# Another order of work in two attention phases, and the causal mask of one maximum pass moved from TensorE to VectorE

**Profiler page.** One profiled execution on the slowest core, in us unless ns is written; L12 is line 12 of the kernel. 1 busy time (PEld: TensorE's weight loads), 2 busy tenths in 40 slices (PEclk: granted clock), 3 DMA queues, 4 the chain that ended last, 5 costly groups with the idle time before them and its releaser, 6 DMA issues. The chain is left out here.

```text
span 3758.9 us, 50585 instructions
## 1 busy us (share of the span) xinstructions
PE 3388.9 (90%) x18956; PEld 2271.8 (60%) x18956; DVE 2195.6 (58%) x4225; ACT 1402.9 (37%) x2586; POOL 1019.0 (27%) x1470
## 2 busy tenths in 40 slices
PE   6999999999996999999999995988999999987772
PEld 4555555555543888888888884555555555543661
DVE  3555455455452657767658654655766666654258
ACT  2453443443432323323233222443544554443112
POOL 2121121121112213213123113433333333321035
PEclk9999999999998999999999997989999999998686
DMA  8345454444423212213214104554554453531322
GB/s 149 60 83 101 71 90 102 69 77 102 62 26 129 79 45 101 90 36 114 76 46 143 45 14 127 87 84 60 113 89 75 96 88 58 107 51 46 123 90 90
DMA packets 180900, 309.41 MB, mean 82 GB/s; under 512 B 16177, under 2 KB 66609, under 8 KB 174513
## 3 DMA queue, kind: packets, MB, share of 16 engines
q1 hardware_dynamic: 178608, 305.64, 37.4%
q10 hardware_dynamic: 2048, 0.53, 0.1%
HBM read 146.20 MB, written 58.72 MB: 55 GB/s over the span
## 5 line engine op out<-in xcount | busy, mean ns | idle before, releaser
L762 DVE TENSOR_REDUCE a_nmax<-a_s 128x1 f32<-128x512 f32 (+3 forms) x1536 | 806.8, 553 | 773.3 <-PE a_s L862 393.2
L721 ACT ACTIVATE a_PT<-a_st 128x512 f32<-128x512 f32 (+3 forms) x1536 | 701.5, 489 | 779.8 <-PE a_st L883 756.1
L883 PE MATMUL a_st<-a_q_stack,a_k_stack 97*128 97x512 f32 (+3 forms) x1536 | 551.5, 402 | 76.8 <-DMA a_q_stack<-a_nmax_T 67.8
L642 POOL TENSOR_SCALAR_AFFINE_SELECT a_PT<-a_PT 128x128 f32<-128x128 f32 x1024 | 308.7, 308 | 1052.0 <-ACT a_PT L721 1041.0
L859 PE MATMUL a_s<-a_k_stack,a_q_stack 96*128 96x512 f32 (+3 forms) x1536 | 548.0, 395 | 31.5 <-DVE a_nmax L762 27.2
L883 PEld LDWEIGHTS a_st<-a_q_stack,a_k_stack 97*128 97x128 f32 x1536 | 276.6, 197 | 298.1 <-issue 134.9
L859 PEld LDWEIGHTS a_s<-a_k_stack,a_q_stack 96*128 96x128 f32 x1536 | 295.0, 197 | 162.1 <-DVE a_nmax L762 70.4
L899 PE MATMUL a_O<-a_PT,a_V 128*32 128x512 f32 (+3 forms) x3072 | 331.9, 504 | 5.2 <-POOL a_PT L642 4.4
L899 PE MATMUL a_SUM<-a_PT,ones 128*32 128x512 f32 (+3 forms) x3072 | 319.9, 488 | 0.0
L814 PE MATMUL a_p<-a_x_hi,a_w_hi 128*128 128x512 f32 x768 | 246.4, 421 | 64.6 <-DVE a_x_lo L736 55.9
L1142 ACT ACTIVATE f_silu_gate<-f_gate 128x512 f32<-128x512 f32 x128 | 76.5, 597 | 477.3 <-PE f_up L1300 477.3
(11 more groups left out here) (170 smaller groups left out, 5401.4 us busy)
## 6 DMA issues: line engine op xcount, KB each, us to landing
a_q_stack<-a_hi SPq DMA_DIRECT2D x128, 256.0 KB, 5.8
a_k_stack<-a_hi SPq DMA_DIRECT2D x128, 256.0 KB, 5.8
a_w_raw<-in_wqkv SPq DMA_DIRECT2D x96, 256.0 KB, 3.9
a_q_stack<-a_lo SPq DMA_DIRECT2D x64, 256.0 KB, 7.1
a_k_stack<-a_lo SPq DMA_DIRECT2D x64, 256.0 KB, 7.3
s_x<-a_xn SPq DMA_DIRECT2D x64, 256.0 KB, 3.3
f_part_raw<-in_wg SPq DMA_DIRECT2D x16, 1024.0 KB, 4.9
f_part_raw<-in_wu SPq DMA_DIRECT2D x16, 1024.0 KB, 4.9
```

What stands on the lines that cost most here:

```text
L642: pool.affine_select(out=diag, in_=diag, compare_op=ALU.is_ge, fill=0.0, base=0, pattern=[[1, P]], channel_multiplier=-1).then_inc(cut_don ...
L721: act.activation(PT[:, u % 8, 0:width], st_bank[u % 2][:, 0:width], ACT.Exp).then_inc(exp_done, 1)
L762: dve.tensor_reduce(dst, s_bank[u % 2][:, 0:width], AX.X, ALU.max, negate=True).then_inc(max_done, 1)
L883: pe.matmul(st_bank[u % 2][:, 0:(h + 1) * HS - q0], KS[n % 2][0:97, kt // 4, j, kt % 4 * P:(kt % 4 + 1) * P], QS[n % 2][0:97, h, j, q0 - h ...
```

**Old kernel.**

| | first attention phase | second attention phase |
|---|---|---|
| stretch read | 400 to 700 us | 2500 to 2800 us |
| TensorE busy (matmul) | 291.43 us | 282.27 us |
| TensorE weight loads | 168.19 us | 165.73 us |
| VectorE busy | 158.11 us | 191.89 us |
| ScalarE busy | 130.14 us | 145.11 us |
| GpSimd busy | 61.25 us | 109.22 us |
| granted clock | 0.98 | 0.95 |

**Reference program.**

```python
qkv = jnp.einsum('bsh,oh->bso', hidden_states, w_qkv)       # second layer: + Wqkv_b, then rotary
scores = jnp.einsum('bhqd,bhkd->bhqk', q, k) * scale
scores = jnp.where(causal, scores, jnp.finfo(scores.dtype).min)
probs = jax.nn.softmax(scores, axis=-1)
attn = jnp.einsum('bhqk,bhkd->bhqd', probs, v)
return jnp.einsum('bsh,oh->bso', attn, w_o)                 # first layer only
```

**Modification.** The plan gets new places, one set for each phase (`PLACES[rope]`), a longer estimate for the row of maxima (`ROW`, 4.5 us after `nT` where 2.6 us stood), other estimates of single costs, and on TensorE a preference for staying among the float32 products or among the others (`near`), with 0.1 us reckoned for each change between them. These act on both attention phases. In the first one (`own_mask`) the matmul of the mask is left out; GpSimd writes once a mask of 128 x 512 (zeros, and -1e30 above the diagonal in the last 128 columns), and for diagonal tiles VectorE adds mask and scores, negates and takes the minimum in one instruction, with the sums themselves written to a bfloat16 tile that nothing reads.

```diff
+PLACES = {
+    False: dict(
+        chunks=(-0.107, 0.131, 0.296, 0.403), v=(0.433, 0.76), last_chunks=(0.036, 0.159, 0.353, 0.57), last_v=(0.447, 0.486), tile_0=3.518,
+        tile_4=3.998, tile_step=0.104, st=((0.077, 0.42), (0.436, 0.866)), pv=0.02, s=(-0.003, 0.48, 0.51, 0.86), long=0.051, same=0.024, norm=-7.678,
+        lo=0.046, vb=-0.337, w=-1.614, x=-1.229),
+    True: dict(
+        chunks=(-0.033, -0.089, 0.256, 0.42), v=(0.469, 0.709), last_chunks=(-0.121, 0.062, 0.35, 0.527), last_v=(0.441, 0.417), tile_0=3.562,
+        tile_4=4.044, tile_step=0.115, st=((-0.018, 0.433), (0.489, 0.941)), pv=-0.018, s=(-0.04, 0.351, 0.544, 0.887), long=0.129, same=0.017,
+        norm=-8.821, lo=0.016, vb=-0.299, w=-1.115, x=-1.51),
+}
...
-    D, LINK, BACK = {}, 0.21, 0.12
+    D, LINK, BACK, ROW = {}, 0.22, 0.22, 4.5
+    places = PLACES[rope]
...
-        for h, (first, last) in enumerate(((0.05, 0.42), (0.55, 0.98))):
+        for h, (first, last) in enumerate(places["st"]):
...
-    s = s_spaced(0, 0, -0.5, -0.1)
+    s = s_spaced(0, 0, -0.6, -0.3)
...
-            return max(t, after(("nT", e[1], e[2])) + 2.6)
+            return max(t, after(("nT", e[1], e[2])) + ROW)
...
-                at, place, name = min((c for c in can if c[0] <= soon), key=lambda c: c[1])
+                near = ("pv", "y", "vb", "xT", "rows") if engine == "PE" and was_wide else ()
+                at, place, name = min((c for c in can if c[0] <= soon), key=lambda c: c[1] - (places["same"] if c[2] in near else 0.0))
...
+        if engine == "PE":
+            wide = e[0] in ("pv", "y", "vb", "xT", "rows")
+            start += 0.1 if wide != was_wide else 0.0
+            was_wide = wide
...
+        own_mask = bias is None
+        if own_mask:
+            mask, masked = sb("mask", [P, HS]), sb("masked", [P, 2, HS], BF16)
...
+                    if own_mask and qt // 4 == ch:
+                        dve.tensor_tensor_reduce(masked[:, u % 2, 0:width], s_bank[u % 2][:, 0:width], mask[:, HS - width:HS], scale=-1.0, scalar=3e38,
+                                                 op0=ALU.add, op1=ALU.min, accum_out=dst).then_inc(max_done, 1)
+                    else:
+                        dve.tensor_reduce(dst, s_bank[u % 2][:, 0:width], AX.X, ALU.max, negate=True).then_inc(max_done, 1)
...
-                    if qt // 4 == ch:
+                    if qt // 4 == ch and not own_mask:
                         last = pe.matmul(s_bank[u % 2][:, width - P:width], c.ident_b[:, :], c.tri[:, :], start=False, stop=True,
```

More of the change, by code:

```diff
@@ L235, in line @@
         lines.setdefault(engine, {})[name] = list(placed)
-    chunk_at = {m: ((0.0, 0.12, 0.25, 0.36), (0.44, 0.5)) if m % G == G - 1 else ((0.0, 0.12, 0.25, 0.40), (0.55, 0.7)) for m in range(N)}
+    chunk_at = {m: (places["last_chunks"], places["last_v"]) if m % G == G - 1 else (places["chunks"], places["v"]) for m in range(N)}
     def tile_at(t):
         b, tt = t // TT, t % TT
-        return 4 * b + 3.55 + 0.11 * tt if tt < 4 else 4 * b + 4.02 + 0.12 * (tt - 4)
+        return 4 * b + places["tile_0"] + places["tile_step"] * tt if tt < 4 else 4 * b + places["tile_4"] + places["tile_step"] * (tt - 4)
     st = []
@@ L250, in attention_plan @@
             begin = [placed[HG * kt][0] for kt in range(4 * h + 4)] + [n + last, n + last + 0.03]
-            pv += [(begin[kt + 1] + 0.02, ("pv", n, h, kt)) for kt in range(4 * h + 4)]
-    s = s_spaced(0, 0, -0.5, -0.1)
+            pv += [(begin[kt + 1] + places["pv"], ("pv", n, h, kt)) for kt in range(4 * h + 4)]
+    s = s_spaced(0, 0, -0.6, -0.3)
     for n in range(N):
-        s += s_spaced(n, 1, n - 0.04, n + 0.48) + (s_spaced(n + 1, 0, n + 0.5, n + 0.86) if n + 1 < N else [])
+        s += s_spaced(n, 1, n + places["s"][0], n + places["s"][1]) + (s_spaced(n + 1, 0, n + places["s"][2], n + places["s"][3]) if n + 1 < N else [])
     proj = []
@@ L257, in attention_plan @@
         for c, p in enumerate(chunk_at[m][0] if m else (0, 0, 0, 0)):
-            proj += spaced([("proj", m, c, k) for k in range(6)], [1] * 6, m - 1 + p, m - 1 + p + 0.1)
+            proj += spaced([("proj", m, c, k) for k in range(6)], [1] * 6, m - 1 + p, m - 1 + p + places["long"])
         for h, p in enumerate(chunk_at[m][1] if m else (0, 0)):
-            proj += spaced([("v", m, h, k) for k in range(6)], [1] * 6, m - 1 + p, m - 1 + p + 0.1)
+            proj += spaced([("v", m, h, k) for k in range(6)], [1] * 6, m - 1 + p, m - 1 + p + places["long"])
     groups = range(N)
@@ L266, in attention_plan @@
     line("PE", "proj", proj)
-    line("PE", "vb", [(m - 0.3, ("vb", m, h)) for m in groups for h in range(2)])
+    line("PE", "vb", [(m + places["vb"], ("vb", m, h)) for m in groups for h in range(2)])
     line("PE", "rows", [(-9, ("rows", m, h)) for m in groups for h in range(2)])
@@ L271, in attention_plan @@
     line("ACT", "exp", [(p, ("exp",) + e[1:]) for p, e in st])
-    line("ACT", "hi", [(p, ("hi", e[1], e[2])) for p, e in proj if e[0] == "proj" and e[3] == 5])
-    line("ACT", "flat", [(p, ("flat", e[1], e[2])) for p, e in proj if rope and e[0] == "proj" and e[3] == 5])
+    line("ACT", "hi", [(p + places["lo"], ("hi", e[1], e[2])) for p, e in proj if e[0] == "proj" and e[3] == 5])
+    line("ACT", "flat", [(p + places["lo"], ("flat", e[1], e[2])) for p, e in proj if rope and e[0] == "proj" and e[3] == 5])
     line("ACT", "VT", [(p, ("VT", e[1], e[2])) for p, e in proj if e[0] == "v" and e[3] == 5])
-    line("ACT", "V", [(m - 0.3, ("V", m, h)) for m in groups for h in range(2)])
+    line("ACT", "V", [(m + places["vb"], ("V", m, h)) for m in groups for h in range(2)])
     line("ACT", "nT", [(-9, ("nT", m, h)) for m in groups for h in range(2)])
-    line("ACT", "w_hi", [(m - 1.2, ("w_hi", m, i)) for m in groups for i in range(3)])
-    line("ACT", "x_hi", [(4 * b - 1.4, ("x_hi", b, k)) for b in range(B) for k in range(KT)])
+    line("ACT", "w_hi", [(m + places["w"], ("w_hi", m, i)) for m in groups for i in range(3)])
+    line("ACT", "x_hi", [(4 * b + places["x"], ("x_hi", b, k)) for b in range(B) for k in range(KT)])
     line("ACT", "xT_out", [(tile_at(t) + 0.12, ("xT_out", t)) for t in (tiles if out_T else ())])
@@ L281, in attention_plan @@
     line("DVE", "rows_min", [(-9, ("rows_min", m)) for m in groups])
[L282 to L285, removed]
+    line("DVE", "swap", [(p + places["lo"], ("swap", e[1], e[2])) for p, e in proj if rope and e[0] == "proj" and e[3] == 5])
+    line("DVE", "turn", [(p + places["lo"], ("turn", e[1], e[2])) for p, e in proj if rope and e[0] == "proj" and e[3] == 5])
+    line("DVE", "lo", [(p + places["lo"], ("lo", e[1], e[2])) for p, e in proj if e[0] == "proj" and e[3] == 5])
+    line("DVE", "norm", [(n + (0.5, 1.0)[h] + places["norm"], ("norm", n, h)) for n in groups for h in range(2)])
     line("DVE", "ys", [(tile_at(t) + 0.08, ("ys", t)) for t in tiles])
     line("DVE", "yn", [(tile_at(t) + 0.1, ("yn", t)) for t in tiles])
-    line("DVE", "x_lo", [(4 * b - 1.4, ("x_lo", b, k)) for b in range(B) for k in range(KT)])
+    line("DVE", "x_lo", [(4 * b + places["x"], ("x_lo", b, k)) for b in range(B) for k in range(KT)])
     line("POOL", "cut", [(p, ("cut",) + e[1:]) for p, e in st if e[3] >= 4 * e[2]])
@@ L291, in attention_plan @@
     line("POOL", "sin", [(p, ("sin", e[1], e[2])) for p, e in proj if rope and e[0] == "proj" and e[3] == 5])
-    line("POOL", "w_lo", [(m - 1.2, ("w_lo", m, i)) for m in groups for i in range(3)])
+    line("POOL", "w_lo", [(m + places["w"], ("w_lo", m, i)) for m in groups for i in range(3)])
     line("POOL", "pow", [(tile_at(t) + 0.09, ("pow", t)) for t in tiles])
@@ L426, in cost @@
             w = width(e[2], e[3]) if k == "st" else s_width(e[3], e[4])
-            return max(0.11, 0.01 + w / 2400) + (0.05 if k == "s" and e[3] // 4 == e[4] else 0.0)
+            return max(0.11, 0.02 + w / 2400) + (0.06 if rope and k == "s" and e[3] // 4 == e[4] else 0.0)
         if k == "pv":
-            return 0.2 + width(e[2], e[3]) * 0.00336
+            return 0.15 + width(e[2], e[3]) * 0.00336
         if k == "exp":
@@ L436, in cost @@
         return {"proj": 0.465, "v": 0.465, "vb": 0.45, "rows": 0.11, "xT": 0.45, "hi": 0.64, "flat": 0.71, "VT": 0.65, "V": 0.65, "nT": 0.9,
-                "w_hi": 0.64, "x_hi": 1.05, "xT_out": 0.63, "rows_min": 0.2, "swap": 0.75, "turn": 0.9, "lo": 0.7, "norm": 2.7, "ys": 2.1,
+                "w_hi": 0.64, "x_hi": 1.05, "xT_out": 0.63, "rows_min": 0.2, "swap": 0.75, "turn": 0.95, "lo": 0.8 if rope else 0.7, "norm": 2.7, "ys": 2.1,
                 "yn": 0.57, "x_lo": 1.4, "cut": 0.33, "cos": 1.3, "sin": 1.3, "w_lo": 1.36, "pow": 0.63}.get(k, 0.62)
@@ L442, in attention_plan @@
     heads = {engine: dict.fromkeys(q, 0) for engine, q in lines.items()}
-    ring = 0.0
+    ring, was_wide = 0.0, False
     left = sum(len(q) for engine in lines.values() for q in engine.values())
@@ L524, in attention_phase @@
```

(12 more changed lines are left out.)

**Estimate beforehand.** The prediction took TensorE to bound both attention phases; 26 (mask) + 25 and 5 (row waits) + 10 (product changes) = 66 us off 3760 gave 3694, stated as 3698 us, between 3650 and 3745.

**Outcome.** The kernel now needs 2.6% less time.

The changed kernel takes 3659.77 us (median of four runs, 3652.13 to 3674.2) against 3759.85 us: a ratio of 0.9738, with a 95% interval of 0.9708 to 0.9769, or 100 us less. The profiled execution took 3652.13 us, the fastest of the four; its span is 3650.1 us.

A forecast was written before the change was run, and what follows sets the result against it.

The forecast's parts named there:

- What bounds the phases: Both attention phases: TensorE, busy 290 and about 280 of each 300 us, sets the end; added VectorE work costs little.
- The price of a mask product: First attention phase: each of 512 mask products left out saves TensorE 0.05 us, 26 us in all.
- The waits of the second phase: Second attention phase: TensorE waits about 50 us for the row of maxima; the longer estimate returns half, 25 us.
- a share of 10 us: Both attention phases: fewer changes between full float32 products and the others may return another 10 us.
- 5 us of waits for the row: First attention phase: the same wait for the row of maxima is small there, counted as 5 us less.
- The strongest rival: Both phases: new order makes TensorE wait more, idle time half as large again (18 + 40 us), 3792 us; slower 0.11.

**Why the prediction was right in its direction and too small in its sum.**

**The main cause.** Forecast were 3698 us, from a sum of 66 us less; it became 100 us less. The kernel went from 3759.85 to 3659.77 us because TensorE, which bounds both attention phases, lost 512 mask products in the first phase, and in the second 34 us of idle time, above all long waits for the row of maxima, and 24 us of busy time with the same matmuls. With the mask moved alone, in the old order, the kernel took 3718.39 us, 40.9 us less; with the order changed alone 3695.66 us, 63.6 us less, of which 56.6 us lie in the second phase by the profile and 10.7 us in the first.

**What bounds the phases.** It was said that TensorE sets the end of both and that work added to VectorE costs little. That held: leaving the mask out altogether, so that VectorE kept its old instruction, took 3722.86 us, no less than the fused pass on VectorE, and TensorE waited 11.4 us for maxima in both kernels. Each fused pass has an accumulator read of 83 ns behind it, but with the mask moved alone VectorE's busy time in the first phase only went from 607.1 to 610.1 us.

**The price of a mask product: mis-sized.** It was put at 0.05 us from the distance to the next start, 0.04 us, and so at 26 us for 512. The runs give about 0.07 to 0.08 us: 40.9 us with the mask moved, 35.1 us with it left out, each divided by 512. In both, TensorE spent more of the first phase at the low level of its clock (64 and 71 us of busy time, against 53); with half of that difference given back, the phase's gains of 36.7 and 33.2 us are both an estimated 42 us, 0.08 us a product. The step that failed is the reading of that distance as the whole cost. Starts of pipelined matmuls lie close, but the same stretch from one score matmul to another, with two products in it, took 0.87 us, and 0.72 us with both left out. Of the 0.15 us, 0.11 lay ahead of the start of the projections behind the products, and 0.04 behind that start. With a product over 32 instead of 128 columns the run was not faster (ratio 1.0007, interval 0.9996 to 1.0018) and the stretch took 0.86 us, so nearly all of the cost is per product and not per column; more time at the low clock (69 against 53 us) may have hidden a few us of gain in that run. The product brings a weight load of its own, 100 ns between loads of 196 ns, and a change from float32 scores to bfloat16; which of the two makes the 0.075 us was not taken apart. The Trainium skill, in "TensorE: Matmul & The Clock Gate", section "Back-to-back issue gap", says that in a stream of load and matmul pairs the spacing is set by both, about 81 ns a matmul at 128 columns; the 70 to 80 ns here lie near it, and by that figure the term would have been an estimated 41 us. The Trainium skill, in the same page's section "LDWEIGHTS (loading the stationary operand)", ties a load's time to the columns of the stationary operand, which are the same in both products; their load records, 100 and 101 ns, agree, but the float32 loads of the score matmuls, of as many columns, took 196 ns.

**The waits of the second phase: the right mechanism, and the size near for these waits alone.** About 50 us of waits for the row of maxima were reckoned, and half of it was counted back, 25 us. They were 46.2 us and fell by 29.4, to 16.8 us. The phase gave 58.2 us in the profiled executions, because more changed than these waits. TensorE's waits for maxima ahead of the score matmuls fell from 18.4 to 4.5 us, its waits for ScalarE's exponentials rose from 4.5 to 13.4 us, and idle time fell by 34 us in all; the other 24 us are busy time, which the sum put at nothing for this phase but a share of 10 us. With nothing but the row's estimate raised from 2.6 to 4.5 us in that phase, the kernel took 3726.25 us, 33.0 us less, and the waits for the row fell to 10.2 us: the mechanism was the one named, and nearly four fifths of these waits could be filled. The estimate is not the only way to it: with all of the change but the short estimate in that phase, the kernel took 3672.28 us and the waits were 14.8 us.

**The clock behind the waits: left out of the sum.** Of those 24 us of busy time a part is the clock. In the kernel before, TensorE stood idle for 7.62 us until the row of maxima had come (start and length, in brackets the idle time before and what ended it):

```profile
3358.58 1.22 PE L883 MATMUL a_st<-a_q_stack,a_k_stack 97*128 97x512 f32 x2 [7.62 <-DMA a_q_stack<-a_nmax_T]
```

The windows around it show (window, length, busy time and count of PE, PEld, DVE, ACT and POOL, granted clock, DMA share, GB/s):

```profile
3350.00:3358.50 8.50, 0.95 (x3) 0.44 (x3) 1.54 (x3) 0.00 (x0) 0.00 (x0) 0.60 1.05 120
3358.50:3362.00 3.50, 3.42 (x8) 2.03 (x8) 1.44 (x3) 1.73 (x4) 0.58 (x2) 0.50 0.00 0
3362.00:3366.00 4.00, 4.00 (x22) 1.59 (x21) 2.49 (x4) 1.83 (x4) 1.20 (x4) 0.58 0.61 100
3366.00:3380.00 14.00, 13.40 (x113) 7.44 (x109) 8.52 (x19) 7.42 (x18) 2.86 (x10) 1.00 0.25 29
```

The work behind the wait began at a granted clock of 0.50, the 1.2 GHz level, and came back to 1.00: this wait was paid a second time. The same holds for all five waits for the row that were longer than 6 us: in the 2 us behind each, the granted clock was 0.50. A score matmul of 512 columns with its mask product behind it shows the price: 0.43 us between their starts at the low level, 0.23 at the high one.

```profile
3362.49 0.63 PE L859 MATMUL a_s<-a_k_stack,a_q_stack 96*128 96x512 f32 x1
3362.92 0.33 PE L862 MATMUL a_s<-tri,ident_b 128*128 128x128 bf16 x1
...
3366.97 0.39 PE L859 MATMUL a_s<-a_k_stack,a_q_stack 96*128 96x512 f32 x1
3367.20 0.23 PE L862 MATMUL a_s<-tri,ident_b 128*128 128x128 bf16 x1
```

Summed over the second phase in windows of 5 us, as 2 x (1 - clock) x busy time, TensorE worked at the low level for 91 us before and for 68 us after. About half of the difference is saved time, an estimated 11 to 12 of the 24 us. Neither part of the order shows this gain by itself: with the estimate raised alone it was 100 us at the low level and 1049.8 us busy, and with all of the change but that estimate 88 us and 1047.3 us, in an execution that was the slowest of its four. With the whole new order and the mask still a matmul it was 65 us and 1027.8 us. The other 12 us or so are not settled; waits shorter than the overlap of two records would be counted as busy, but that is only argued.

**The first phase's order and the changes of kind: small, as said.** The order alone shortened the first phase by 10.7 us, where 5 us of waits for the row and a share of 10 us for fewer changes between full float32 and other products were counted. These waits were called small; over the whole phase they were 21.5 us and fell to 9.8 us in the changed kernel. The plan's own lists have 613 instead of 663 such changes in the first phase and 587 instead of 595 in the second; at the 0.1 us that the plan reckons that would be 6 us, and no run measured it alone.

**The strongest rival**, that the new order would make TensorE wait more, did not come true: idle time fell by 34 us in the second phase and kept its size in the first, where the order alone took 8.2 us off it and the mask moved alone added 8.6. The price of that rival was too low: half of the idle time was put at about 18 and 40 us, from stretches in the middle of the phases; with their starts and ends the phases had 103.7 and 116.9 us, and half of that is 52 and 58.

**What to carry to other kernels.**

A small matmul between larger ones is priced by a stretch with it and the same stretch without it, not by its record (237 ns here) nor by the distance to the next start (0.04 us): it cost about 0.075 us, and a quarter of its columns cost nearly the same. Where a plan is made from estimates, the estimate of one transfer that ends in a wait of TensorE is worth measuring first; here one number, 2.6 to 4.5 us, was worth 33 us of 3760 in the old order. Beside the waits, the busy time at the low clock is summed for each kernel: filling one kind of wait did not lower it here (91 us before, 100 us with the longer estimate alone), and the whole order did (65 us, with the mask product kept). Two measures against the same wait are not added up: 46.1 and 33.0 us made 58.6 us.

**What the runs showed of the hardware that was not expected.**

A matmul over 32 columns, put between float32 score matmuls, was no cheaper than one over 128: its record was 196 instead of 237 ns long, but the next start came 0.04 us later in both. And a tensor_tensor_reduce with an accumulator output is recorded as two instructions that overlap: the pass takes what the plain maximum takes (686 against 688 ns over 512 columns), and the accumulator read of 83 ns ends about when the pass does. In the kernel with the mask moved alone, a pass over 256 columns ran from 196.40 to 196.82 us, its read from 196.75 to 196.83, VectorE's next instruction began at 196.75, and the score matmul that waited for the maximum started at 196.88. So 512 such reads, 42.6 us by their records, made VectorE's busy time in the phase only 3 us longer.
